# The value product with the low probabilities, issued behind the next head's scores

## The chip, the cores and the metric

The kernel runs on one core of a Trainium2 chip. The metric is the device time of a run in microseconds, the median of several runs. Before the change it is 1407.61 us, over 3 runs from 1406.30 to 1408.17.

## The reference, cut to what matters

The whole computation is two layers over 8 sequences of 128 tokens with 512 features; each adds a block to `x`. The first is two mixtures of low-rank experts one after the other. The second, which has nearly all the time, is grouped attention over a paged cache and then a third mixture of experts. The attention part:

```
q = rmsnorm(x Wq^T) -> rope      # 32 heads of 128
k = rmsnorm(x Wk^T) -> rope      # 8 heads of 128
v = x Wv^T                       # 8 heads of 128
k_all = [k_cache[block_table] (512 keys), k (128 keys)]      # v_all alike
scores = q . k_all * SCALE, masked beyond cache_seqlens
probs = softmax(scores)
o = probs . v_all
out = o Wo^T
```

Each key and value head serves 4 query heads.

## The kernel before, in words

**Split products.** Every product in full precision is three products in TensorE's faster float format: each operand is kept as a high part and a low part (the operand less its high part), and high times high, high times low, low times high are summed (`mm3`, L284 to L288). ScalarE makes the high parts (`hi`, L882), VectorE the low parts (`lo`, L969), GpSimd the low parts of the weights and of the cached values.

**Steps.** The attention is a loop of 64 steps, one for each pair of a key head and a sequence, and two steps' work stands beside each other. `body(i, prev, cur, nxt)` on each engine handles for step i: the softmax of its own four heads (`cur`), the values and the output product of step i-1 (`prev`), and the projections of step i+1 (`nxt`). `run` (L735) calls it for i from -1 to 64, with all three flags set from 1 to 62; step 63 has no `nxt`, step 64 only `prev`. Each engine works through its own queue in the order that `body` writes, and waits on semaphores.

**TensorE's order in a step (L1153).** Transposes of probability tile 1; scores of head 0; the query projection; value product of tile 0; transposes of tile 2; scores of head 1; value product of tile 1; transposes of tile 3; scores of head 2; value product of tile 2; transposes of tile 4; scores of head 3; the key and value projection; value products of tiles 3 and 4; transposes of the new queries and cached keys; transposes of tile 0 of the step's own probabilities; output product; transposes of the new keys.

**A value product** (`values`, L1125) is three matmuls for one tile of 128 keys into one bank: the high and the low part of the values by the high probabilities (L1134, L1135), then the high part of the values by the low probabilities (L1137). It waits for `hi_done` (ScalarE's copy `pt_hi`, L887) before the first and `lo_done` (VectorE's `pt_lo`, L974) before the third.

**Waits that matter here.** `turn` (L1092) waits until VectorE has read the block of transposes before last, whose bank it writes. `scores(i, h)` (L1111) waits for `maxed` of head h-2, whose two banks it writes. The masked maximum (L983) and `neg_top` (L990) on VectorE lead to ScalarE's exp (L891), and that to the normalisation (L1003, head 1 on ScalarE, L929). TensorE's `turn_probs(n, 0)` waits for the normalised heads.

**ScalarE's order in a step (L894).** `w_hi`; `pt_hi` of tile 1; exp 0; `q_raw`; `pt_hi` of tile 2; `v_hi`; `pt_hi` of tile 3; exp 1; `pt_hi` of tile 4; exp 2; scaling of head 1; exp 3; the new keys' and values' copy and squares; `ot_hi`; the queries', cached keys' and tile 0's high parts; the query squares.

**VectorE's order in a step (L1005).** `pt_lo` of tile 1; maximum of head 0, its normalisation; `q_a` (queries by cosines, L1018); `pt_lo` of tile 2; maxima of heads 1 and 2; `pt_lo` of tile 3; maximum of head 3; `pt_lo` of tile 4; normalisation of heads 2 and 3; `ot_lo`; the new keys' rotation; the low parts for queries, keys and tile 0; the sum into `att`.

**GpSimd's order in a step (L817).** `w_lo` (L808); `q_b` (L828) and the sum into `q_a` (L835); `v_lo` (L841); two gathers of the cache (L801); the keys' and queries' roots (L854 to L865); two gathers.

Of the kernel before, what the change touches and what calls it, by code (L numbers as in the profile page):

```python
# [42 lines left out]
KT = CACHE // P  # L43
# [68 lines left out]
def turn_no(i, j):  # L112


    return i.turned(j - QUERIES) if i.first else i.turned(j)
# [563 lines left out]
BANK_S, BANK_T, BANK_O, BANK_P = 0, 4, 6, 7  # L679
# [4 lines left out]
def attention(nc, t, ps, cst, prob, ahead, w_hi, w_lo, x1_split, rope_tab, mask_tab, att):  # L684
    ident = cst[:, C_ID:C_ID + P]
    with ExitStack() as ctx:
# [18 lines left out]
        v_hi, v_lo = pair("v_hi", [P, KT + 1, P], F32R), pair("v_lo", [P, KT + 1, P], F32R)  # L705
        top, neg_top = sb("top", [P, QPK]), sb("neg_top", [P, QPK])
        den, inv = sb("den", [P, QPK]), sb("inv", [P, QPK])
        pt_hi, pt_lo = pair("pt_hi", [P, DM], F32R), pair("pt_lo", [P, DM], F32R)
# [5 lines left out]
        q_done, kv_done, s_done, turned, kc_turned, kn_turned, pv_done, o_done = (  # L714
            sem(n) for n in ("q_done", "kv_done", "s_done", "turned", "kc_turned", "kn_turned", "pv_done", "o_done"))
# [362 lines left out]
        @block.tensor  # L1078
        def _(pe):
            def group_base(m):  # L1080

                base = ((m.times(1) // SEQS) % 2) * GW
                return base if isinstance(base, int) else pe.snap(base)

            def project(n, base, at, width, out, done):
                for c in range(CT):
                    x = xs[n.parity][:, c * P:c * P + P], xs[n.parity][:, DM + c * P:DM + c * P + P]
                    w = [part[:, ds(base + (at + c * width), width)] for part in (w_hi, w_lo)]
                    ins = mm3(pe, out, x, w, c == 0, c == CT - 1)
                ins.then_inc(done, 1)  # L1090

            def turn(i, j, blocks):  # L1092

                no = turn_no(i, j)
                if i.first:
                    pe.wait_ge(lo_done, no)
                else:
                    pe.wait_ge(lo_done, no - 1)
                bank = BANK_T + j % 2
                for n, block_ap in enumerate(blocks):  # L1100
                    ins = pe.transpose(ps[:, bank, n * P:n * P + P], block_ap, ident)  # L1101
                ins.then_inc(turned, 1)

            def turn_probs(i, j):

                if j == 0:
                    pe.wait_ge(normed, i.times(3, 0))
                    pe.wait_ge(normed_1, i.times(1, 0))
                turn(i, j, [prob[:, 1 - i.parity, h, j * P:j * P + P] for h in range(QPK)])

            def scores(i, h):  # L1111
                if h == 0:
                    pe.wait_ge(lo_done, turn_no(i.plus(-1), QUERIES) + 1)
                    pe.wait_ge(kc_lo_done, i.times(1, 1))
                if not (isinstance(i.trip, int) and i.off == 0 and h < 2):
                    pe.wait_ge(maxed, i.times(4, h - 1))
                q = slice(h * P, h * P + P)
                for a in range(2):
                    out, k = ps[:, BANK_S + 2 * (h % 2) + a, 0:KEYS // 2], slice(a * KEYS // 2, (a + 1) * KEYS // 2)
                    if h == 0 and a == 1:  # L1120
                        pe.wait_ge(kn_lo_done, i.times(1, 1))
                    ins = mm3(pe, out, (qt_hi[:, q], qt_lo[:, q]), (kt_hi[:, k], kt_lo[:, k]), True, True)
                ins.then_inc(s_done, 1)

            def values(i, j):  # L1125

                v = 1 - i.parity
                if j == 0:
                    pe.wait_ge(v_lo_done, i.times(1, 0))
                    if not (isinstance(i.trip, int) and i.off == 1):  # L1130
                        pe.wait_ge(o_lo_done, i.times(1, -1))
                out, p_hi, p_lo = ps[:, BANK_O, :], pt_hi[j % 2][:, :], pt_lo[j % 2][:, :]
                pe.wait_ge(hi_done, turn_no(i, j) + 1)
                pe.matmul(out, v_hi[v][:, j, :], p_hi, start=(j == 0), stop=False)  # L1134
                pe.matmul(out, v_lo[v][:, j, :], p_hi, start=False, stop=False)  # L1135
                pe.wait_ge(lo_done, turn_no(i, j) + 1)
                pe.matmul(out, v_hi[v][:, j, :], p_lo, start=False, stop=(j == KT)).then_inc(pv_done, 1)  # L1137

            def output_hi(base):

                for h in range(QPK):
                    at = base + (QW + KVW + h * DM)
                    for part in (w_hi, w_lo):
                        pe.matmul(ps[:, BANK_P, :], ot_hi[:, h * P:h * P + P], part[:, ds(at, DM)], start=(h == 0 and part is w_hi), stop=False)

            def output_lo(base):

                for h in range(QPK):
                    ins = pe.matmul(ps[:, BANK_P, :], ot_lo[:, h * P:h * P + P], w_hi[:, ds(base + (QW + KVW + h * DM), DM)],
                                    start=False, stop=(h == QPK - 1))  # L1150
                return ins

            def body(i, prev, cur, nxt):  # L1153
                n = i.plus(1)
                if nxt:
                    qkv_base = group_base(n)
                if prev:
                    o_base = group_base(i.plus(-1))
                    turn_probs(i, 1)
                if nxt:  # L1160
                    if not n.first:
                        pe.wait_ge(x_in[n.parity], n.half(n.parity) * 16)
                    if cur:
                        pe.wait_ge(w_lo_done, i.times(1, 6))
                    else:
                        pe.wait_ge(first_lo_done, 4)
                if cur:
                    scores(i, 0)
                if nxt:
                    if prev and not (isinstance(i.trip, int) and i.off == 1):  # L1170
                        pe.wait_ge(summed, i.times(1, -1))
                    project(n, qkv_base, 0, DM, ps[:, BANK_P, :], q_done)
                if prev:
                    values(i, 0)
                    turn_probs(i, 2)
                if cur:
                    scores(i, 1)
                if prev:
                    values(i, 1)
                    turn_probs(i, 3)  # L1180
                if cur:
                    scores(i, 2)
                if prev:
                    values(i, 2)
                    turn_probs(i, 4)
                if cur:
                    scores(i, 3)
                if nxt:
                    if not cur:
                        pe.wait_ge(first_lo_done, 5)  # L1190
                    pe.wait_ge(q_copied, n.times(1, 1))
                    project(n, qkv_base, QW, 2 * P, ps[:, BANK_P, 0:2 * P], kv_done)
                if prev:
                    values(i, 3)
                    values(i, 4)
                if nxt:
                    pe.wait_ge(q_roped, n.times(1, 1))
                    turn(i, QUERIES, [q_a[:, h * P:h * P + P] for h in range(QPK)])
                    pe.wait_ge(kv_in[n.parity], n.half(1) * 16 * KT)
                    if cur:  # L1200
                        pe.wait_ge(maxed, i.times(4, 3))
                    for j in range(KT):
                        ins = pe.transpose(ps[:, BANK_KC, j * P:j * P + P], kv[n.parity][:, j, 0:P], ident)
                    ins.then_inc(kc_turned, 1)
                if prev:
                    if nxt:
                        pe.wait_ge(kv_copied, n.times(1, 1))
                    elif not cur:
                        pe.wait_ge(summed, i.times(1, -1))
                    pe.wait_ge(w_lo_done, (i.times(1, 7) if nxt else STEPS + SEQS - 1))  # L1210
                if cur:
                    turn_probs(n, 0)
                if prev:
                    pe.wait_ge(o_hi_done, i.times(1, 0))
                    output_hi(o_base)
                if nxt:
                    pe.wait_ge(k_roped, n.times(1, 1))
                    pe.transpose(ps[:, BANK_KN, SPARE], k_a[:, :], ident).then_inc(kn_turned, 1)
                if prev:
                    pe.wait_ge(o_lo_done, i.times(1, 0))  # L1220
                    output_lo(o_base).then_inc(o_done, 1)

            run(pe, body)


# [262 lines left out]
```

## Time and profile before

| | |
|---|---|
| median of 3 runs | 1407.61 us |
| span of the profiled execution | 1402.1 us |
| around the span, by the median | 5.5 us |
| TensorE matmuls | 1310.0 us busy, 93% |
| TensorE weight loads | 1074.7 us, 77% |
| VectorE | 1134.7 us, 81% |
| ScalarE | 847.9 us, 60% |
| GpSimd | 846.5 us, 60% |
| granted TensorE clock, mean | 0.985 |

The profiled execution's own time is its span and what lies around it; a time of its own beside the span is not given, so the median of the three runs, whose ends are 1.9 us apart, stands for it: 1407.61 us beside a span of 1402.1. Busy matmul time overstates TensorE, as matmuls are pipelined and overlap in the rows. The loop of the attention fills most of the span, from about 120 to 1340 us.

### The profile page before, as it was taken

The numbers are of one execution on the slowest core, as the hardware profiler recorded it, in microseconds if no ns is written. First come the engines' busy times: TensorE is split into PE (matmuls) and PEld (weight loads), VectorE is DVE, ScalarE is ACT, GpSimd is POOL, SyncE is SP. The second block draws the span as 40 slices with busy tenths as digits, with TensorE's granted clock in tenths as the row PEclk, the third lists the DMA queues.
The fourth block names the chain that finished last, engine by engine and source line by source line (L and its number), as shares of the span: only waits on it lengthen the run. The fifth ranks groups of instructions, "written<-read, shape, count | busy, mean of one in ns | idle before, by whom it ended". The sixth has DMA issues, their size and how long they took to land. (4 is left out here: it accounts for less than half of the span.)

```text
span 1402.1 us, 28460 instructions
## 1 busy us (share of the span) xinstructions
PE 1310.0 (93%) x7280; PEld 1074.7 (77%) x7280; DVE 1134.7 (81%) x2469; ACT 847.9 (60%) x2123; POOL 846.5 (60%) x982
## 2 busy tenths in 40 slices
PE   5976999999999999999999999999999999999969
PEld 4765878778887877788787878878777777878747
DVE  6455888888888888888888888888888887889754
ACT  5224666676666667666666766666666666666610
POOL 3307666666666666667666666666666666666220
PEclk9997999999999999999999999999999999999989
DMA  7244333322333333233333323333332333332041
GB/s 280 97 136 134 109 112 112 103 96 90 108 108 112 112 103 99 88 107 108 112 112 103 98 89 107 108 112 112 103 102 87 109 105 112 112 103 76 6 124 61
DMA packets 77268, 149.61 MB, mean 107 GB/s; under 512 B 10816, under 2 KB 31680, under 8 KB 76992
## 3 DMA queue, kind: packets, MB, share of 16 engines
q1 hardware_dynamic: 64960, 115.80, 25.5%
q0 software_dynamic: 12288, 33.57, 7.5%
q8 instruction: 10, 0.16, 0.0%
q14 instruction: 10, 0.08, 0.0%
HBM read 138.32 MB, written 11.01 MB: 107 GB/s over the span
## 5 line engine op out<-in xcount | busy, mean ns | idle before, releaser
L891 ACT ACTIVATE prob<-prob,neg_top,r_q 128x640 f32<-128x640 f32 x256 | 235.7, 921 | 327.8 <-DVE neg_top L990 326.4
L801 POOL DMA_INDIRECT kv<-in_kv,rows x256 | 264.0, 1031 | 107.3 <-issue 54.5
L974 DVE TENSOR_TENSOR pt_lo<-ps,pt_hi 128x512 fp32r<-128x512 f32 x320 | 218.7, 683 | 31.8 <-ACT pt_hi L887 31.5
L983 DVE CUSTOM_DVE_ANT_0 prob<-ps,mask 128x640 f32<-128x640 f32 x256 | 207.6, 811 | 7.3 <-PE ps L288 2.9
L1101 PE MATMUL ps<-cst,prob 128*128 128x128 f32 x1280 | 195.6, 275 | 2.7 <-DVE prob L1003 2.2
L887 ACT ACTIVATE pt_hi<-ps 128x512 fp32r<-128x512 f32 x320 | 188.7, 590 | 12.1 <-PE ps L1101 11.4
L286 PE MATMUL ps<-w_hi,xs 128*128 (+1 forms) x512 | 181.2, 354 | 13.9 <-DVE w_lo L966 12.0
L1101 PEld LDWEIGHTS ps<-cst,prob 128*128 128x128 f32 x1280 | 154.5, 140 | 45.4 <-DVE prob L1003 11.4
L286 PE MATMUL ps<-kt_hi,qt_hi 128*128 128x320 f32 x512 | 181.5, 354 | 4.1 <-DVE top L983 3.3
L287 PE MATMUL ps<-w_lo,xs 128*128 (+1 forms) x512 | 175.0, 342 | 0.0
L288 PE MATMUL ps<-w_hi,xs 128*128 (+1 forms) x512 | 174.8, 341 | 0.0
L990 DVE TENSOR_TENSOR neg_top<-top,neg_r_q 128x1 f32<-128x1 f32 x256 | 158.6, 620 | 19.5
L1137 PE MATMUL ps<-pt_lo,v_hi 128*128 128x512 f32 x320 | 139.3, 435 | 36.0 <-DVE pt_lo L974 36.0
L288 PE MATMUL ps<-kt_hi,qt_lo 128*128 128x320 f32 x512 | 158.7, 310 | 0.0
L287 PE MATMUL ps<-kt_lo,qt_hi 128*128 128x320 f32 x512 | 158.6, 310 | 0.0
L828 POOL TENSOR_TENSOR q_b<-q_raw,rope 128x512 f32<-128x512 f32 x64 | 86.7, 1354 | 107.8 <-ACT q_raw L911 107.8
L1137 PEld LDWEIGHTS ps<-pt_lo,v_hi 128*128 128x128 f32 x320 | 59.9, 187 | 97.5 <-DVE pt_lo L974 89.4
L286 PEld LDWEIGHTS ps<-w_hi,xs 128*128 128x128 f32 x512 | 98.7, 193 | 37.9 <-issue 17.0
L1135 PE MATMUL ps<-pt_hi,v_lo 128*128 128x512 f32 x320 | 126.9, 396 | 0.0
L1134 PE MATMUL ps<-pt_hi,v_hi 128*128 128x512 f32 x320 | 125.9, 393 | 0.0
L835 POOL TENSOR_TENSOR q_a<-q_a,q_b 128x256 f32<-128x256 f32 x128 | 90.6, 728 | 42.1 <-DVE q_a L1018 41.8
L1018 DVE TENSOR_TENSOR q_a<-q_raw,rope 128x512 f32<-128x512 f32 x64 | 111.4, 1740 | 5.4 <-issue 2.8
(241 smaller groups left out, 3073.8 us busy)
## 6 DMA issues: line engine op xcount, KB each, us to landing
xs<-x_split SPq DMA_DIRECT2D x64, 512.0 KB, 3.3
mask<-mask_tab SPq DMA_DIRECT2D x64, 320.0 KB, 3.9
w_raw<-in_att_w SPq DMA_DIRECT2D x63, 320.0 KB, 2.9
rope<-rope_tab SPq DMA_DIRECT2D x64, 256.0 KB, 3.6
kv<-in_kv,rows POOLq DMA_INDIRECT x256, 3.0
prob<-in_att_w SPq DMA_DIRECT2D x1, 2560.0 KB, 12.9
mask_tab<-mask_part SPq DMA_DIRECT2D x8, 320.0 KB, 2.2
x<-in_x SPq DMA_DIRECT2D x2, 1024.0 KB, 8.2
```

What stands on the lines that cost most here:

```text
L286: pe.matmul(out, lhs[0], rhs[0], start=start, stop=False)
L287: pe.matmul(out, lhs[0], rhs[1], start=False, stop=False)
L288: return pe.matmul(out, lhs[1], rhs[0], start=False, stop=stop)
L801: pool.indirect_dma_start(kv[p][:, j, :], None, t["kv"], bass.IndirectOffsetOnAxis(ap=rows[p][:, j:j + 1], axis=0)).then_inc(kv_in[p], 16)
L887: act.activation(out, ps[:, bank, 0:width], ACT.Copy).then_inc(hi_done, 1)
L891: act.activation(prob[:, i.parity, h, :], prob[:, i.parity, h, :], ACT.Exp, bias=neg_top[:, h:h + 1], scale=r_q[i.parity][:, h:h + 1], acc ...
L974: dve.tensor_tensor(out, ps[:, bank, 0:width], hi_part.bitcast(F32), ALU.subtract).then_inc(lo_done, 1)
L983: dve.tensor_tensor_reduce(prob[:, p, h, :].rearrange("p (a k) -> p a k", a=2), ps[:, BANK_S + 2 * (h % 2):BANK_S + 2 * (h % 2) + 2, 0:KEY ...
L990: dve.tensor_tensor(neg_top[:, h:h + 1], top[:, h:h + 1], neg_r_q[p][:, h:h + 1], ALU.mult).then_inc(biased, 1)
L1101: ins = pe.transpose(ps[:, bank, n * P:n * P + P], block_ap, ident)
L1135: pe.matmul(out, v_lo[v][:, j, :], p_hi, start=False, stop=False)
L1137: pe.matmul(out, v_hi[v][:, j, :], p_lo, start=False, stop=(j == KT)).then_inc(pv_done, 1)
```

## The change

In each step, `values` is cut in two. `values_hi` issues the two products with the high probabilities, `values_lo` the one with the low probabilities and its wait. TensorE then issues the scores of the next head between the two, for tiles 0, 1 and 2. The transposes of the tile two further on, which stood ahead of those scores, stand behind them and behind `values_lo`. For tile 3 the key and value projection is between the two halves; for tile 4, the transposes of the new queries. No instruction is added or removed, and the other engines' code is as it was.

```diff
-            def values(i, j):
+            def values_hi(i, j):
...
-                out, p_hi, p_lo = ps[:, BANK_O, :], pt_hi[j % 2][:, :], pt_lo[j % 2][:, :]
                 pe.wait_ge(hi_done, turn_no(i, j) + 1)
-                pe.matmul(out, v_hi[v][:, j, :], p_hi, start=(j == 0), stop=False)
-                pe.matmul(out, v_lo[v][:, j, :], p_hi, start=False, stop=False)
+                for part in (v_hi, v_lo):
+                    pe.matmul(ps[:, BANK_O, :], part[v][:, j, :], pt_hi[j % 2][:, :], start=(j == 0 and part is v_hi), stop=False)
+
+            def values_lo(i, j):
+
                 pe.wait_ge(lo_done, turn_no(i, j) + 1)
-                pe.matmul(out, v_hi[v][:, j, :], p_lo, start=False, stop=(j == KT)).then_inc(pv_done, 1)
+                pe.matmul(ps[:, BANK_O, :], v_hi[1 - i.parity][:, j, :], pt_lo[j % 2][:, :],
+                          start=False, stop=(j == KT)).then_inc(pv_done, 1)
...
                 if prev:
-                    values(i, 0)
+                    values_hi(i, 0)
+                if cur:
+                    scores(i, 1)
+                if prev:
+                    values_lo(i, 0)
                     turn_probs(i, 2)
-                if cur:
-                    scores(i, 1)
-                if prev:
-                    values(i, 1)
+                    values_hi(i, 1)
+                if cur:
+                    scores(i, 2)
+                if prev:
+                    values_lo(i, 1)
                     turn_probs(i, 3)
-                if cur:
-                    scores(i, 2)
-                if prev:
-                    values(i, 2)
+                    values_hi(i, 2)
+                if cur:
+                    scores(i, 3)
+                if prev:
+                    values_lo(i, 2)
                     turn_probs(i, 4)
-                if cur:
-                    scores(i, 3)
+                    values_hi(i, 3)
                 if nxt:
...
                     project(n, qkv_base, QW, 2 * P, ps[:, BANK_P, 0:2 * P], kv_done)
                 if prev:
-                    values(i, 3)
-                    values(i, 4)
+                    values_lo(i, 3)
+                    values_hi(i, 4)
+                    if not nxt:
+                        values_lo(i, 4)
                 if nxt:
                     pe.wait_ge(q_roped, n.times(1, 1))
                     turn(i, QUERIES, [q_a[:, h * P:h * P + P] for h in range(QPK)])
+                    if prev:
+                        values_lo(i, 4)
```

## Rows read from the trace of the kernel before

**Rows 1.** Windows: stretch; busy us (x count) of PE, PEld, DVE, ACT, POOL; granted clock; DMA.
```profile
656.00:1297.00 641.00, 619.45 (x3538) 513.12 (x3537) 552.50 (x1193) 425.98 (x1088) 428.18 (x511) 1.00 0.32 103
```
**Rows 2.** Groups of TensorE: line, shape, count; busy us, mean ns; idle before, releaser.
```profile
L1137 PE MATMUL ps<-pt_lo,v_hi 128*128 128x512 f32 x320 | 139.3, 435 | 36.0 <-DVE pt_lo L974 36.0
```
**Rows 3.** Timeline of GpSimd: start us, us, engine, line; first and last of 61.
```profile
165.79 1.56 POOL L808 TENSOR_TENSOR w_lo<-w_raw,w_hi 128x640 f32 x1
...
1297.22 1.57 POOL L808 TENSOR_TENSOR w_lo<-w_raw,w_hi 128x640 fp32r<-128x640 f32 x1
```
**Rows 4.** Timeline of the exceptional step: TensorE, VectorE, ScalarE, TensorE.
```profile
635.02 0.60 PE L1101 MATMUL ps<-cst,prob 128*128 128x128 f32 x4
...
640.73 0.69 DVE L1018 TENSOR_TENSOR q_a<-q_raw,rope 128x512 f32<-128x512 f32 x1
...
644.91 0.60 ACT L887 ACTIVATE pt_hi<-ps 128x512 fp32r<-128x512 f32 x1 [0.46 <-PE ps L1101]
...
652.80 0.60 PE L1101 MATMUL ps<-cst,prob 128*128 128x128 f32 x4
```
**Rows 5.** Timeline of VectorE, one usual step.
```profile
716.12 1.78 DVE L1018 TENSOR_TENSOR q_a<-q_raw,rope 128x512 f32<-128x512 f32 x1
...
718.43 0.81 DVE L983 CUSTOM_DVE_ANT_0 prob<-ps,mask 128x640 f32<-128x640 f32 x1
...
724.11 0.55 DVE L1003 TENSOR_SCALAR prob<-prob,inv 128x640 f32<-128x640 f32 x1
...
731.51 1.69 DVE L990 TENSOR_TENSOR neg_top<-top,neg_r_q 128x1 f32<-128x1 f32 x1
```
**Rows 6.** Timeline of ScalarE, the same step.
```profile
719.56 0.93 ACT L891 ACTIVATE prob<-prob,neg_top,r_q 128x640 f32<-128x640 f32 x1 [2.04 <-DVE neg_top L990]
...
720.48 0.58 ACT L887 ACTIVATE pt_hi<-ps 128x512 fp32r<-128x512 f32 x1
721.05 0.93 ACT L891 ACTIVATE prob<-prob,neg_top,r_q 128x640 f32<-128x640 f32 x1
...
722.74 0.92 ACT L891 ACTIVATE prob<-prob,neg_top,r_q 128x640 f32<-128x640 f32 x1
...
724.83 0.59 ACT L887 ACTIVATE qt_hi<-ps 128x512 fp32r<-128x512 f32 x1
725.31 0.60 ACT L946 ACTIVATE kt_hi<-ps 128x512 fp32r<-128x512 f32 x1
```
**Rows 7.** Timeline of GpSimd, the same step.
```profile
727.77 0.19 POOL L863 TENSOR_SCALAR rms_q<-ssq_q 128x4 f32<-128x4 f32 x1 [1.59 <-ACT sq L954]
...
731.61 1.56 POOL L808 TENSOR_TENSOR w_lo<-w_raw,w_hi 128x640 f32 x1
```
**Rows 8.** Timeline of TensorE, the same step.
```profile
714.62 0.39 PE L286 MATMUL ps<-kt_hi,qt_hi 128*128 128x320 f32 x1
...
715.58 0.39 PE L1134 MATMUL ps<-pt_hi,v_hi 128*128 128x512 f32 x1
...
716.28 0.60 PE L1101 MATMUL ps<-cst,prob 128*128 128x128 f32 x4
716.64 0.39 PE L286 MATMUL ps<-kt_hi,qt_hi 128*128 128x320 f32 x1
...
717.83 0.40 PE L1135 MATMUL ps<-pt_hi,v_lo 128*128 128x512 f32 x1
718.56 0.51 PE L1137 MATMUL ps<-pt_lo,v_hi 128*128 128x512 f32 x1 [0.34 <-DVE pt_lo L974]
718.90 0.60 PE L1101 MATMUL ps<-cst,prob 128*128 128x128 f32 x4
719.30 0.41 PE L286 MATMUL ps<-kt_hi,qt_hi 128*128 128x320 f32 x1
...
720.29 0.28 PE L286 MATMUL ps<-w_hi,xs 128*128 x1
...
724.72 0.66 PE L1101 MATMUL ps<-cst,prob 128*128 128x128 f32 x4
```

More of the change, by code:

```diff
@@ L1173, in body @@
                 if prev:
-                    values(i, 0)
-                    turn_probs(i, 2)
+                    values_hi(i, 0)
                 if cur:
@@ L1178, in body @@
                 if prev:
-                    values(i, 1)
-                    turn_probs(i, 3)
+                    values_lo(i, 0)
+                    turn_probs(i, 2)
+                    values_hi(i, 1)
                 if cur:
@@ L1183, in body @@
                 if prev:
-                    values(i, 2)
-                    turn_probs(i, 4)
+                    values_lo(i, 1)
+                    turn_probs(i, 3)
+                    values_hi(i, 2)
                 if cur:
                     scores(i, 3)
+                if prev:
+                    values_lo(i, 2)
+                    turn_probs(i, 4)
+                    values_hi(i, 3)
                 if nxt:
```

## The prediction

> **What bounds the kernel now.** I read the windows first, for where the time lies and at what clock; then TensorE's groups, for what it waits for; then one step of the attention loop on each engine, to see who waits for whom. The reader should see this. Between 656 and 1297 us TensorE shows work for 619.45 of 641 us at a granted clock of 1.00, the upper level, 2.4 GHz [rows 1]. It looks like the bound. But the product with the low probabilities (L1137) stands 36.0 us idle for VectorE's `pt_lo`, over 320 of them [rows 2]. These waits are what the change goes for.
>
> The period of the loop comes from the `w_lo` subtractions on GpSimd, one a step: from 165.79 to 1297.22 us there are 61, so 60 steps in 1131.43 us, 18.86 us each [rows 3]. TensorE alone would be quicker. In one exceptional step, from the first transposes at 635.02 to those at 652.80, it has no wait for `pt_lo`, and takes 17.78 us [rows 4]. So some 1.08 us a step are TensorE waiting, and another loop has the period. I call the end of head 1's masked maximum T. It starts at 718.43 and takes 0.81, so T is 719.24 [rows 5]. The loop, from there:
> - ScalarE: exp of head 1 at 719.56, the copy `pt_hi` of key tile 4 at 720.48, exp of head 2 at 721.05, exp of head 3 at 722.74 [rows 6]. It waits nowhere for longer than 0.1 us.
> - The exp of head 3 is followed, in ScalarE's order, by the copies and squares that GpSimd's mean of squares waits for at 727.77, and then by GpSimd's last two gathers and `w_lo` at 731.61 [rows 7].
> - VectorE's `neg_top` of the next head 0 starts at 731.51 and ends at 733.20, with that `w_lo` (731.61 and some 1.57) [rows 3, 5, 7]. After it come exp 0, `q_a`, `pt_lo` of tile 2, and the next T.
>
> A side branch runs from the normalised head 3 through TensorE's next transposes and output products to that `neg_top`, and comes in within 0.1 us of the `w_lo`. Beside it nothing in this loop waits for TensorE today. TensorE's two stalls a step (tiles 2 and 4) are room that the loop leaves it.
>
> **The change part by part.** It adds and removes no instruction, no transfer and no semaphore; SyncE's and GpSimd's queues keep their order. Only TensorE's order changes: in each step a score head now stands ahead of the last product of the tile before it and of the next block of transposes.
>
> *The stalls that go.* Unstalled, the three products of a tile take 0.70 us (715.58 to 716.28), so one takes 0.23 and a high pair 0.47 [rows 8]. At tile 2 the second high product starts at 717.83, the low one at 718.56 in place of 718.06, and the transposes follow at 718.90, after 0.34 in place of 0.23 [rows 8]: 0.5 and 0.1, 0.6 us; tile 4 is alike. 1.08 us a step is thus the ceiling of the gain, and `pt_lo` is covered in the new order: behind head 3's scores (0.96 to 0.99 us [rows 8]) and behind the queries' transposes.
>
> *What is late next.* Head 3's scores need T, because they overwrite the bank that head 1's maximum reads. In the old order they start at 719.30 [rows 8], T and 0.06: just released. In the new order TensorE reaches them early. Today head 1's scores start at 714.62, behind a low product (0.23) and a block of transposes (0.36, 716.28 to 716.64 [rows 8]), so they now start at 714.03. From there: scores 0.96, low 0.23, transposes 0.36, high 0.47, scores 0.96, low 0.23, transposes 0.36, high 0.47, together 4.04, so 718.07. It waits to 719.30 again: the stall of tile 2 has only moved, at 1.2 us.
>
> *What is moved behind it.* The transposes of tile 4, at 718.90 today, had started 0.34 us before T and ended (0.60 long) at 719.50, when ScalarE was still in exp 1: the copy `pt_hi` of tile 4 began at 720.48 the moment ScalarE was free [rows 6, 8]. In the new order they stand behind head 3's scores and tile 2's low product. From T: 0.06 to the release, 0.99 for the scores (719.30 to 720.29) and some 0.07 more of restart after a stall (a low product's 0.34 against 0.23 above shows 0.1), 0.23 for the low product, 0.60 for the transposes, 0.03 to ScalarE: the copy starts at T+1.98. In ScalarE's queue exp 2, the scaling of head 1 and exp 3 stand behind it. A copy gives way to the next work after 0.48 (724.83 to 725.31 [rows 6]), so exp 2 starts at T+2.46 in place of T+1.81 (721.05): 0.65 us later. That cover is gone, and this is the term that decides. That ScalarE does wait there when TensorE is late is shown by the exceptional step: the copy at 644.91 waited 0.46 us for TensorE's transposes [rows 4].
>
> *Who passes the 0.65 on.* Exp 3 (0.65 later) leads to `w_lo` without a wait that could take it up, and to the normalised head 3 (724.11 and 0.55, so 724.66), for which TensorE's next transposes at 724.72 are waiting already [rows 5, 8]. TensorE would be there at T+1.1, and today's 4.43 from 720.29 to 724.72, less tile 4's stall 0.6, plus 0.59 moved: at T+5.5, 724.8, against a head that is now ready at 725.3. So TensorE gets a second stall of 0.5 us, and both sides of the loop close 0.65 later.
>
> *The rest of the moves* I take at nothing. `pt_hi` of tiles 2 and 3 come later by 0.1 and 1.0 us, but `pt_lo` of tile 2 stands behind `q_a` (716.12 and 1.78, so 717.9, just ahead of the maximum at 718.43) [rows 5], and exp 1 waits for T; the scores of heads 1 and 2 come earlier than VectorE takes them; tile 4's low product, behind the queries' transposes, ends before ScalarE reaches `ot_hi`. Should one of these be just uncovered, it costs 0.1 us a step.
>
> *The sum.* The steps with both a head in softmax and a head in values are 1 to 63, so 63 x 0.65 = 41 us on the profiled span of 1402.1; what lies around the span is 5.5 us by the median 1407.6 of the three runs, and I leave that as it is. 1402.1 + 41 + 5.5 = 1448.6, forecast **1448 us**. Bounds of the term: without restart and wake, and with the shorter scores, exp 2 is at T+2.33, 0.52 later; with a release after 0.12 us and the copy held for its whole 0.60, T+2.65, 0.84. That is 33 to 53 us, 1440 to 1460. I take the middle, since the rows for restart and pitch are of this very place.
>
> The trace says that TensorE is not the blocker, though it is busy 619.45 of 641 us [rows 1]. The Trainium skill, page "Perfetto Trace Analysis", section "Optimization Strategies", says that where the matmul engine idles for others, those engines are to be optimised. By that rule an edit of TensorE's order alone brings nothing, 1407.6; the rows of ScalarE above say more, that it costs.
>
> **Rivals.**
> 1. *TensorE is the bound after all* (the other side). The place is ScalarE's copy of tile 4. If transposes came in time for it (by 720.48), or ScalarE had 0.7 us of room behind it, the stalls would simply go: 17.78 in place of 18.86 a step, 61 steps, 66 us, 1342. For it: 36.0 us of waits on L1137. Against it: the transposes would end at T+1.95, and ScalarE needs them at T+1.24.
> 2. *VectorE's and GpSimd's products change places.* `q_a` takes 1.78 us at 716.12 beside GpSimd's `q_b`, but 0.69 in the exceptional step [rows 4, 5]. If it came to run first in every step, T would be 1.09 earlier, the net -0.44 a step: 27 us, 1381. Both start from exp 0, which the change doesn't touch; nothing shows a cause for a flip. The Trainium skill, page "SBUF — State Buffer", section "SBUF: two separate sides", calls the port pair of these two engines an exclusive lock that goes to whichever starts first. The two durations of `q_a` agree with a lock; `neg_top`, begun 0.10 us ahead of `w_lo` and yet ending with it, does not look like first come.
> 3. *Room that I don't see takes the delay up*: some wait of the loop under 0.1 us in the rows shown is larger in fact. All of it hidden: 1407. Half of it: 0.3 a step, 1427.
>
> **How the numbers follow.** Forecast 0.80; rival 1 0.06; rival 2 0.04; rival 3 0.05 whole and 0.05 half. Slower by over 0.2% (2.8 us, about what can be told from no change) is 0.85, faster 0.10, within 0.2% 0.05. The range holds the forecast with its bounds and a margin of 0.03 us a step on either side: 1438 to 1462; it leaves out the rivals, which hold 0.20 together.
>
> **What would show it.** Right: the period about 19.5 us; L1137's idle time near nothing; in its place head 3's scores waiting about 1.2 us for `top`, and transposes of `prob` waiting 0.5 us for the normalised head; ScalarE's tile 4 copy waiting about 0.7 us for TensorE; exp 1 to exp 2 growing from 1.49 to 2.15 us. Wrong: if exp 2 keeps its distance to exp 1, or if `q_a` shrinks to 0.69.

## The result

The changed kernel takes 1440.62 us (median of 4 runs, 1438.07 to 1441.81); the kernel before beside it takes 1406.95 (4 runs). The ratio is 1.0235, with a 95% interval of 1.0215 to 1.0256: slower by 33 us, 30 to 36 by the interval. The profiled execution took 1441.81 us, with a span of 1440.0. The forecast was 1448, its range 1438 to 1462.

The first view of the kernel after is TensorE's groups (line, shape, count; busy us, mean ns; idle before, releaser), and behind it two rows of its waits (engine, line, releaser: us in total, times, longest).

```profile
L286 PE MATMUL ps<-kt_hi,qt_hi 128*128 128x320 f32 x512 | 170.6, 333 | 77.4 <-DVE top L983 76.6 <-DVE kt_lo L1053 0.8
L1101 PE MATMUL ps<-cst,prob 128*128 128x128 f32 x1280 | 195.5, 275 | 22.8 <-DVE prob L1003 21.8 <-issue 0.9
L1139 PE MATMUL ps<-pt_lo,v_hi 128*128 128x512 f32 x320 | 131.6, 411 | 0.5 <-DVE pt_lo L974 0.5
```

```profile
ACT pt_hi L887 <- PE ps L1101: 90.6, 135, 4.2
PE ps L286 <- DVE top L983: 76.6, 61, 3.3
```

The wait for `pt_lo` is gone: 36.0 us before [rows 2], 0.5 now. In its place TensorE waits 76.6 us for the masked maximum, 61 times, and 21.8 us for the normalised head. The row to stop at is the first of the waits. ScalarE's `pt_hi` now waits 90.6 us for TensorE's transposes; that sum was 11.4 before. Summed by place in the order, 37 us of it (63 waits) are the copy of tile 4, behind exp 1. Some 45 us more (66 waits) lie ahead of exp 1, which waits for head 1's maximum in any case. In this part of a usual step nobody waited for TensorE before; now ScalarE does.

One usual step of the kernel after, by engine (start us, us, engine, line), answers to rows 5 to 8. First VectorE:

```profile
733.67 1.79 DVE L1018 TENSOR_TENSOR q_a<-q_raw,rope 128x512 f32<-128x512 f32 x1
...
735.99 0.81 DVE L983 CUSTOM_DVE_ANT_0 prob<-ps,mask 128x640 f32<-128x640 f32 x1
...
741.86 0.16 DVE L996 RECIPROCAL inv<-den 128x1 f32<-128x1 f32 x1 [0.32 <-ACT prob L891]
742.06 0.62 DVE L1003 TENSOR_SCALAR prob<-prob,inv 128x640 f32<-128x640 f32 x1
...
749.61 1.69 DVE L990 TENSOR_TENSOR neg_top<-top,neg_r_q 128x1 f32<-128x1 f32 x1
```

TensorE, the same step:

```profile
735.17 0.39 PE L1134 MATMUL ps<-pt_hi,v_lo 128*128 128x512 f32 x1
...
736.86 0.42 PE L286 MATMUL ps<-kt_hi,qt_hi 128*128 128x320 f32 x1 [1.29 <-DVE top L983]
...
737.84 0.40 PE L1139 MATMUL ps<-pt_lo,v_hi 128*128 128x512 f32 x1
738.07 0.60 PE L1101 MATMUL ps<-cst,prob 128*128 128x128 f32 x4
...
742.73 0.66 PE L1101 MATMUL ps<-cst,prob 128*128 128x128 f32 x4 [0.34 <-DVE prob L1003]
```

ScalarE, the same step:

```profile
737.12 0.92 ACT L891 ACTIVATE prob<-prob,neg_top,r_q 128x640 f32<-128x640 f32 x1 [1.38 <-DVE neg_top L990]
...
738.71 0.60 ACT L887 ACTIVATE pt_hi<-ps 128x512 fp32r<-128x512 f32 x1 [0.57 <-PE ps L1101]
739.21 0.91 ACT L891 ACTIVATE prob<-prob,neg_top,r_q 128x640 f32<-128x640 f32 x1
...
740.83 0.91 ACT L891 ACTIVATE prob<-prob,neg_top,r_q 128x640 f32<-128x640 f32 x1
```

GpSimd, the first and the last of the 61 `w_lo` and the one that ends this step:

```profile
167.22 1.57 POOL L808 TENSOR_TENSOR w_lo<-w_raw,w_hi 128x640 f32 x1
...
749.70 1.57 POOL L808 TENSOR_TENSOR w_lo<-w_raw,w_hi 128x640 f32 x1
...
1332.07 1.56 POOL L808 TENSOR_TENSOR w_lo<-w_raw,w_hi 128x640 fp32r<-128x640 f32 x1
```

Read them from T, the end of head 1's maximum: 735.99 + 0.81 = 736.80. Head 3's scores are released at T+0.06 after 1.29 us of idleness. The transposes of tile 4 follow at T+1.27 and the copy starts at T+1.91; it started at T+1.24 before [rows 5, 6]. Exp 2 starts at T+2.41 instead of 1.81, exp 3 at T+4.03 instead of 3.50. The period is (1332.07 - 167.22) / 60 = 19.41 us, before 18.86 [rows 3]. That is 0.56 a step and 33.4 us over the 60 periods. The medians are 33.7 us apart. The two profiled spans differ by 37.9: the other 4.5 us lie ahead of the first of these `w_lo` and behind the last, 1.4 and 3.1. Spans and medians need not agree closer than that, as the profiled execution of the kernel before was a short one: with the 1.8 us that lie around the span of every execution that lists both, it took 1403.9 us, 3 under its median.

### The profile page after: what moved, and what is told of

It reads as the page before. It is cut to its first block and busy times, and to the rows that moved or that the text cites. A ratio compares the mean times of both kernels' runs of the same rounds, so it can differ in the third digit from the quotient of the medians.

```text
span 1440.0 us, 28460 instructions
## 1 busy us (share of the span) xinstructions
PE 1291.4 (90%) x7280; PEld 1074.6 (75%) x7280; DVE 1143.8 (79%) x2469; ACT 847.9 (59%) x2123; POOL 846.8 (59%) x982
## 5 line engine op out<-in xcount | busy, mean ns | idle before, releaser
L887 ACT ACTIVATE pt_hi<-ps 128x512 fp32r<-128x512 f32 x320 | 190.2, 594 | 90.6 <-PE ps L1101 90.6
L286 PE MATMUL ps<-kt_hi,qt_hi 128*128 128x320 f32 x512 | 170.6, 333 | 77.4 <-DVE top L983 76.6
L1101 PE MATMUL ps<-cst,prob 128*128 128x128 f32 x1280 | 195.5, 275 | 22.8 <-DVE prob L1003 21.8
L286 PEld LDWEIGHTS ps<-kt_hi,qt_hi 128*128 128x128 f32 x512 | 96.6, 189 | 110.0 <-DVE top L983 103.1
L1134 PE MATMUL ps<-pt_hi,v_hi 128*128 128x512 f32 x320 | 142.5, 445 | 0.0
L1139 PE MATMUL ps<-pt_lo,v_hi 128*128 128x512 f32 x320 | 131.6, 411 | 0.5 <-DVE pt_lo L974 0.5
L1018 DVE TENSOR_TENSOR q_a<-q_raw,rope 128x512 f32<-128x512 f32 x64 | 115.5, 1805 | 5.3 <-issue 3.0
L996 DVE RECIPROCAL inv<-den 128x1 f32<-128x1 f32 x256 | 40.3, 157 | 96.2 <-ACT prob L891 96.1
```

The lines of the kernel that those rows point to most:

```text
L286: pe.matmul(out, lhs[0], rhs[0], start=start, stop=False)
L887: act.activation(out, ps[:, bank, 0:width], ACT.Copy).then_inc(hi_done, 1)
L1134: pe.matmul(ps[:, BANK_O, :], part[v][:, j, :], pt_hi[j % 2][:, :], start=(j == 0 and part is v_hi), stop=False)
L1139: pe.matmul(ps[:, BANK_O, :], v_hi[1 - i.parity][:, j, :], pt_lo[j % 2][:, :], start=False, stop=(j == KT)).then_inc(pv_done, 1)
```

## The experiments

The theories: A, ScalarE's copy of tile 4 comes late, because its transposes stand behind scores that wait for T, and exp 2 and exp 3 are behind it in ScalarE's order. B, what costs is TensorE's own wait for T. C, the later transposes of tiles 2 and 3.

### e1: split kept, tile 4's transposes ahead of head 3's scores

```diff
                     values_hi(i, 2)
+                    turn_probs(i, 4)
                 if cur:
                     scores(i, 3)
                 if prev:
                     values_lo(i, 2)
-                    turn_probs(i, 4)
                     values_hi(i, 3)
...
+                    dve.wait_ge(pv_done, i.times(5, -2))
                     lo(i, 4, pt_lo[0][:, :], DM, pt_hi[0][:, :])
```

> The kernel after, with the transposes of tile 4 ahead of head 3's scores (VectorE's pt_lo of tile 4 now waits for the product that reads the buffer, long done). The split of the value products stays everywhere. Theory A (ScalarE's copy of tile 4 comes late, and exp 2 and exp 3 with it): the copy is on time again, exp 2 is back at 1.80 us after head 1's maximum (T), the period at 18.86, 1407 us. Rival B (what counts is TensorE's own wait for head 1's maximum, 1.2 to 1.3 us a step, that early arrival brings): that wait stays at about 1 us, so does the loss, 1435 to 1441. Rival C (the later transposes of tiles 2 and 3): stays at 1440.

Measured: 1405.3 us, ratio to the kernel before 0.999 (0.9967 to 1.0013). All of the loss is gone with this one move. Rows of VectorE and ScalarE of e1, one step:

```profile
719.50 0.81 DVE L983 CUSTOM_DVE_ANT_0 prob<-ps,mask 128x640 f32<-128x640 f32 x1
...
721.55 0.58 ACT L887 ACTIVATE pt_hi<-ps 128x512 fp32r<-128x512 f32 x1
722.12 0.93 ACT L891 ACTIVATE prob<-prob,neg_top,r_q 128x640 f32<-128x640 f32 x1
```

T is 720.31, the copy starts at T+1.24 without a wait, exp 2 at T+1.81, as before the change. C is out for this loop, as the transposes of tiles 2 and 3 are as late as in the kernel after. For B the run says less: TensorE now waits ahead of tile 4's transposes, 0.30 us for `pt_lo`, and 0.33 for the normalised head, and not 1.2 us for T. These 0.6 us of waits cost nothing either, but it is e2 that decides on B.

### e2: the kernel before, tile 4's transposes alone behind head 3's scores

```diff
                     values(i, 2)
-                    turn_probs(i, 4)
                 if cur:
                     scores(i, 3)
+                if prev:
+                    turn_probs(i, 4)
```

> The kernel before, with one thing moved: the transposes of tile 4 stand behind head 3's scores, without a value product between. Theory A: the copy starts at T+1.67 (T+1.91 in the kernel after, less one product of 0.24), exp 2 at T+2.17 in place of 1.80, exp 3 some 0.33 late, 62 steps: 20 us slower, 1427. Rivals B and C: TensorE's idle time hardly changes and tiles 2 and 3 are as before, so 1407.

Measured: 1427.75 us, ratio 1.0153 (1.0133 to 1.0174), 22 us slower. With no split at all, this move alone brings two thirds of the loss, where B expected none. B's premise was a little off, as TensorE does wait for T here, but only 0.24 us a step, beside 0.40 for `pt_lo`. In the kernel after the wait for T is 1.29. So the wait for T is five times as long there, and the loss only one and a half times (33 us beside 22), while the lateness of the copy goes with the loss. This is what speaks against B. Rows of VectorE, ScalarE and GpSimd of e2:

```profile
708.17 0.81 DVE L983 CUSTOM_DVE_ANT_0 prob<-ps,mask 128x640 f32<-128x640 f32 x1
...
710.66 0.60 ACT L887 ACTIVATE pt_hi<-ps 128x512 fp32r<-128x512 f32 x1 [0.39 <-PE ps L1101]
711.16 0.91 ACT L891 ACTIVATE prob<-prob,neg_top,r_q 128x640 f32<-128x640 f32 x1
...
165.31 1.56 POOL L808 TENSOR_TENSOR w_lo<-w_raw,w_hi 128x640 f32 x1
...
1316.50 1.56 POOL L808 TENSOR_TENSOR w_lo<-w_raw,w_hi 128x640 fp32r<-128x640 f32 x1
```

T is 708.98, the copy at T+1.68, exp 2 at T+2.18: one product (0.23) earlier than in the kernel after. The period is 19.19 us, 0.33 above before. So dose and answer go together in this loop: a copy at T+1.24, 1.68 and 1.91 gives periods of 18.86, 19.19 and 19.41.

### e3: the kernel after, tile 2 in the old order

```diff
                     values_hi(i, 2)
+                    values_lo(i, 2)
+                    turn_probs(i, 4)
                 if cur:
                     scores(i, 3)
                 if prev:
-                    values_lo(i, 2)
-                    turn_probs(i, 4)
                     values_hi(i, 3)
```

> The kernel after, but with tile 2 as before: its low product directly behind its high ones, then the transposes of tile 4, then head 3's scores. Tiles 0, 1, 3 and 4 stay split, the transposes of tiles 2 and 3 stay late. Theory A: 1407, period 18.86. Rival C (the transposes of tiles 2 and 3): 1440. Rival B: TensorE waits for pt_lo of tile 2 instead, some 0.8 us, so most of the loss stays, 1425 to 1435.

Measured: 1407.2 us, ratio 0.9991 (0.9967 to 1.0015). The other tiles' split and the later transposes of tiles 2 and 3 cost and bring nothing in this loop. This is what A forecast. TensorE's waits for `pt_lo` of tile 2, 0.38 us by the middle one of 61, are half of what B had put there and cost nothing.

### e4: the loop itself, `w_lo` out of `neg_top`'s way

e4 has TensorE's order of before. Only GpSimd's queue is changed.

```diff
-                if cur and nxt:
-                    split_w(i.plus(SEQS))
                 if nxt:
                     pool.wait_ge(q_copied, n.times(1, 1))
...
                     ins.then_inc(q_roped, 1)
+                if cur and nxt:
+                    split_w(i.plus(SEQS))
                 if cur:
                     pool.wait_ge(v_hi_done, i.times(1, 1))
```

> TensorE's order as before; on GpSimd, the w_lo subtraction moves from the head of a step to behind the sum into q_a, ahead of v_lo. Theory A has the period in a loop ScalarE - GpSimd - VectorE, in which neg_top of head 0 stands 1.6 us beside w_lo. With w_lo gone from there, exp 0, q_a, T come up to 1.4 us earlier, and TensorE's 17.78 us a step are the floor: between 1342 and 1400, since w_lo may now meet neg_top of heads 1 or 2. If TensorE were the bound: 1407. Slower, if w_lo and v_lo in a row hold neg_top of head 2 by more than 1.4 us.

Measured: 1398.18 us, ratio 0.9948 (0.9929 to 0.9966). It is faster, but by 7 to 8 us and at the slow end of the forecast. Rows of VectorE, GpSimd and TensorE:

```profile
710.51 0.16 DVE L990 TENSOR_TENSOR neg_top<-top,neg_r_q 128x1 f32<-128x1 f32 x1
...
712.75 0.69 DVE L1018 TENSOR_TENSOR q_a<-q_raw,rope 128x512 f32<-128x512 f32 x1 [0.17 <-ACT q_raw L911]
...
712.80 1.80 POOL L826 TENSOR_TENSOR q_b<-q_raw,rope 128x512 f32<-128x512 f32 x1 [3.39 <-ACT q_raw L911]
...
705.97 0.33 PE L1218 MATMUL ps<-cst,k_a 128*128 128x128 f32 x1 [0.72 <-DVE k_a L1049]
```

`neg_top` of head 0 takes 0.16 us instead of 1.69: that hold is gone. `q_a` takes 0.69 instead of 1.78 [rows 5], but here the hold has only changed sides: GpSimd's `q_b`, which starts 0.05 us behind `q_a`, takes 1.80 us, where before it took 1.29 and started 0.05 ahead. VectorE is free earlier all the same. But now TensorE waits, 0.7 to 1.0 us a step, for the rotated new keys: GpSimd computes their root behind two gathers. The old loop had hidden this one.

### e5: and the keys' root ahead of the second gather

```diff
-                        gather(m, range(KT - 2))
+                        gather(m, range(1))
...
+                if more and cur:
+                    gather(m, range(1, 2))
+                if nxt:
                     pool.wait_ge(q_squared, n.times(1, 1))
```

> TensorE's order as before, w_lo later as in e4, and GpSimd's first pair of gathers cut in two: one ahead of the keys' root, one behind it. In e4 no product waits for pt_lo any more, and TensorE waits 0.7 to 0.9 us a step for the rotated keys, which wait for GpSimd's root behind two gathers. With one gather less ahead of it the keys come 1.3 us earlier, that wait goes, and TensorE's own 17.8 to 18.0 us a step are left: 0.8 us x 62 less than e4's 1398, 1345 to 1355. Rival: the gather that moves holds the queries' root, and so neg_top, by what it frees: 1390 to 1400.

Measured: 1323.0 us, ratio 0.938 (0.933 to 0.943): 6.2% faster than the kernel before, and the best version of the study. It beats the lower end of what was expected. TensorE's group for the low product, and the first and the last `w_lo` of 61:

```profile
L1139 PE MATMUL ps<-pt_lo,v_hi 128*128 128x512 f32 x320 | 127.0, 397 | 1.7 <-DVE pt_lo L976 1.7
```

```profile
171.14 1.56 POOL L808 TENSOR_TENSOR w_lo<-w_raw,w_hi 128x640 f32 x1
...
1222.27 1.56 POOL L808 TENSOR_TENSOR w_lo<-w_raw,w_hi 128x640 fp32r<-128x640 f32 x1
```

The period is 17.52 us. Between 200 and 1220 us TensorE's rows show only two waits, of 0.37 us each, so as far as the rows tell TensorE's own work now sets the period. The waits for `pt_lo` are 1.7 us in all, with the old order of TensorE: the waits that the change set out to remove go when the other loop is opened. The floor is 0.3 below the 17.78 that I took from the exceptional step [rows 4]; TensorE's rows of that step show no wait either, so where its 0.3 us are stays open.

### e9: the cut gathers alone

The kernel before with e5's edit of the gathers and `w_lo` where it was.

> The kernel before with only GpSimd's first pair of gathers cut in two, as in e5; w_lo stays at the head of the step. The loop over w_lo holds the same work, so theory A: the period stays 18.86 and the time 1400 to 1410; the gain of e5 needs w_lo out of neg_top's way first. Rival: the keys' rotation is what TensorE waits for in every order: 1350 or so.

Measured: 1407.73 us, ratio 1.0031 (1.0013 to 1.0049), so no gain and 0.3% lost. The two GpSimd edits bring 0.5% and nothing alone and 6.2% together; each frees what the other bound hides.

### e6 and e7: TensorE's orders in the open loop

e6 is e5 with TensorE's order of the kernel after, e7 is e5 with that of e1.

> As e5 on GpSimd, with TensorE's order of the kernel after. Here TensorE's two waits for pt_lo are gone without the split, so the split has nothing left to gain. Theory A: the transposes of tile 4 stand 5.7 us behind tile 0's product in place of 4.7, so ScalarE's copy, exp 2, exp 3 and the normalised head 3 come some 0.7 us later, and TensorE waits for them: 0.5 to 0.7 us a step, 30 to 43 us above e5, 1375 to 1395. Rival (the cost of the change hangs on the wait for head 1's maximum, which is early here): same as e5 within 5 us.

> As e5 on GpSimd, with TensorE's order of e1 (value products split, transposes of tile 4 ahead of head 3's scores). Theory A: the copy is on time, so e5's time within 5 us, 1345 to 1355; the split as such is neutral. Rival (the split itself, or the later transposes of tiles 2 and 3, cost in a loop that TensorE bounds): nearer to e6.

Measured: e6 1353.3 us (ratio 0.9628, 0.9607 to 0.9648), 30 above e5. e7 1366.29 us (0.9718, 0.9697 to 0.9739), 43 above e5, where A said the same time.

For e6 A had the number, but not by its mechanism. ScalarE and VectorE in one step of e5 and then in one of e6: exp 0, `q_a`, head 1's maximum, exp 3.

```profile
709.58 0.92 ACT L893 ACTIVATE prob<-prob,neg_top,r_q 128x640 f32<-128x640 f32 x1 [1.78 <-DVE neg_top L992]
...
711.39 0.69 DVE L1020 TENSOR_TENSOR q_a<-q_raw,rope 128x512 f32<-128x512 f32 x1
...
712.76 0.81 DVE L985 CUSTOM_DVE_ANT_0 prob<-ps,mask 128x640 f32<-128x640 f32 x1
...
718.01 0.92 ACT L893 ACTIVATE prob<-prob,neg_top,r_q 128x640 f32<-128x640 f32 x1
```

```profile
704.63 0.92 ACT L893 ACTIVATE prob<-prob,neg_top,r_q 128x640 f32<-128x640 f32 x1 [1.69 <-DVE neg_top L992]
...
706.34 1.78 DVE L1020 TENSOR_TENSOR q_a<-q_raw,rope 128x512 f32<-128x512 f32 x1
...
708.70 0.81 DVE L985 CUSTOM_DVE_ANT_0 prob<-ps,mask 128x640 f32<-128x640 f32 x1
...
713.59 0.91 ACT L893 ACTIVATE prob<-prob,neg_top,r_q 128x640 f32<-128x640 f32 x1
```

From T to exp 3 are 4.44 us in e5 and 4.08 in e6, and the copy of tile 4 stands at T+1.96 in both. So nothing is lost behind T. What is longer is the way from exp 0 to T, 3.99 us in e5 and 4.88 in e6. There `q_a` takes 1.78 us in 59 of e6's 64 steps, in e5 in 2, and ScalarE's copy of tile 2 waits 1.33 us for its transposes, in e5 0.38. Both would have head 1's maximum start at about the same time; which of them counts was not separated.

In e7 A fails outright. `neg_top`'s groups in e5 and e7, and VectorE, GpSimd and ScalarE of e7 around one of its long steps:

```profile
L992 DVE TENSOR_TENSOR neg_top<-top,neg_r_q 128x1 f32<-128x1 f32 x256 | 76.0, 297 | 19.5
```

```profile
L992 DVE TENSOR_TENSOR neg_top<-top,neg_r_q 128x1 f32<-128x1 f32 x256 | 110.8, 433 | 19.5
```

```profile
715.98 0.60 ACT L889 ACTIVATE pt_hi<-ps 128x512 fp32r<-128x512 f32 x1 [1.40 <-PE ps L1104]
...
717.91 1.57 POOL L808 TENSOR_TENSOR w_lo<-w_raw,w_hi 128x640 f32 x1
...
718.08 1.42 DVE L992 TENSOR_TENSOR neg_top<-top,neg_r_q 128x1 f32<-128x1 f32 x1
```

ScalarE's copy of tile 2 waits 1.40 us for transposes that stand behind head 1's scores; head 1's maximum, behind `pt_lo` of tile 2 in VectorE's order, ends late; and `neg_top` starts at 718.08 inside `w_lo` and is held to its end, 1.42 us. This happens in 32 of the steps, every second one, and the period alternates between 18.98 and 17.39. That is theory C after all, in the open loop.

### e8: all transposes ahead of the scores, split kept

Against e7, in TensorE's order. (VectorE's `pt_lo` of tiles 2 and 3 also waits for the product that reads its buffer, as that of tile 4 does in e1 and e7; those lines are left out here.)

```diff
                     values_hi(i, 0)
+                    turn_probs(i, 2)
                 if cur:
                     scores(i, 1)
                 if prev:
                     values_lo(i, 0)
-                    turn_probs(i, 2)
                     values_hi(i, 1)
+                    turn_probs(i, 3)
                 if cur:
                     scores(i, 2)
                 if prev:
                     values_lo(i, 1)
-                    turn_probs(i, 3)
                     values_hi(i, 2)
                     turn_probs(i, 4)
```

> e7 was 43 us slower than e5, where theory A said the same time. Theory A2: the lateness of any transposes costs once GpSimd's loop is open. In e7 tile 2's stand behind head 1's scores; pt_hi and pt_lo of tile 2 and head 1's maximum, behind them in ScalarE's and VectorE's order, come 0.8 us late, and in every second step neg_top of head 1 then starts inside w_lo and is held 1.4 us. Here the products stay split but the transposes of tiles 2, 3 and 4 all stand ahead of the scores (VectorE's pt_lo waits for the product that reads its buffer). A2: e5's time, 1318 to 1330. Rival D (the split of the products itself costs when TensorE is the bound): stays near e7, 1355 to 1370.

Measured: 1331.32 us, ratio 0.9481 (0.9465 to 0.9497), 35 us better than e7 and 8 above e5, a little outside what A2 allowed. No `neg_top` is above 0.9 us. The lateness of the transposes is thus nearly all of e7's cost, and not the split; which of tiles 2 and 3 weighs how much was not separated. e6 has all three sets late. The 8 us that are left go with another meeting of the two engines, in every second step. VectorE and GpSimd of e8:

```profile
714.47 1.29 POOL L826 TENSOR_TENSOR q_b<-q_raw,rope 128x512 f32<-128x512 f32 x1 [1.95 <-ACT q_raw L913]
...
714.52 1.79 DVE L1020 TENSOR_TENSOR q_a<-q_raw,rope 128x512 f32<-128x512 f32 x1
```

`q_a` takes 1.79 us here and 0.69 in the next step, and these steps last 17.94 and 17.40 us. That the one makes the other is argued from the rows, not shown.

## Why the prediction was right, and where it was off

*The bound.* Right: the period was in the loop over exp, `w_lo` and `neg_top`, and TensorE's stalls were room in it. e1 and e3 shift TensorE's waits about with no effect; e4 and e5 open the loop from GpSimd's side, and the waits for `pt_lo` vanish. The ceiling of 1.08 us a step was too low: the prediction's own two stalls of 0.6 make 1.2, and e5 reached 1.34.

*The term that decides* had the right place and was too large. The copy was forecast at T+1.98 and came at T+1.91: the 0.07 for a restart after the stall was not there, since the scores took 0.98 from start to start, stall or not. Exp 2 was forecast 0.65 later and came 0.60 later. From exp 2 to exp 3 I carried the 0.65 on unchanged, and this is the step that failed most: exp 3 came only 0.53 to 0.58 later. The distance had been 1.69 us [rows 6] and is 1.62 now. It fits that exp 3 stood by for `neg_top` of head 3 before, which ended at 722.70, 0.04 ahead of it, and no longer does; that was not tested. With 0.56 in place of 0.65 a step, 63 steps make 35 us in place of 41; the spans, with the steps at both ends, differ by 37.9. That is 3.1 us of the 8.0 by which 1448.6 lies above the median of 1440.62. Another 3.7 are the 5.5 us around the span: the kernel after shows 1.8 there, and the 5.5 set a median beside the span of a shorter execution. The last 1.2 are the profiled execution's distance above the median of its own kernel. So the steps lost less than forecast, and the sum held nearly half of the miss in a term that has nothing to do with the change.

*Who passes the 0.65 on.* The way over `w_lo` did, with the smaller size. The way over the normalised head 3 took part of it up: its normalisation starts at T+5.26 after and T+4.87 before [rows 5], 0.39 later. VectorE had not waited for exp 3 there before and now waits 0.32 us. So this side had some room, where the prediction saw none.

*What is late next.* Right: head 3's scores are released at T+0.06, the idle row says 1.29 (forecast 1.2), and the second stall at the normalised head is there with 0.34 (forecast 0.5, too long by the room just named).

*The rest of the moves at nothing.* Right in this loop (e3), and wrong as a general statement: e7 shows that tile 2's transposes have room only while GpSimd's loop holds VectorE.

*The rivals.* Rival 1 was priced 0.3 us a step too low, as e5 shows, and its mechanism did not occur. Rival 2 did not occur either: `q_a` is 1.79 us as before. The short `q_a` can be had, from GpSimd's order (e4, 0.69), and TensorE's order can take it away again (e6). Its price of 27 us no run shows: e4 has it together with the free `neg_top` and gains 7 to 8. Rival 3 occurred on a small scale, with the 0.07 us between exp 2 and exp 3. The rule of the Trainium skill, page "SBUF — State Buffer", section "SBUF: two separate sides", that the shared port pair is held by one instruction as a whole, agrees with `neg_top`'s 1.42 us inside `w_lo` in e7. That the first to start gets it is what `q_a` and `q_b` show: `q_a` 0.05 ahead takes 0.69 us (e4), and 0.05 behind 1.79 (e8). It is not what the rows of `neg_top` show: at 749.61 it starts 0.09 ahead of `w_lo` and still ends with it.

The rule on idle matmul engines (the Trainium skill, page "Perfetto Trace Analysis", section "Optimization Strategies") is borne out in one half: the engines that block TensorE brought 6.2% in e5. What the prediction drew from it for an edit of TensorE's order alone, 1407.6 us, came out in e1 and e3, and not in the change itself and e2, which cost 33 and 22 us.

## What to carry to other kernels

A stall on the busiest engine is worth something only if the loop that sets the period runs through it; divide the span of the loop by its steps, follow who waits for whom around one period, and price the move on the engines that this loop runs through. When work is moved behind a wait, look at what it feeds: here the products moved for free, and the transposes that went with them cost 33 us. Once a loop is opened, price every move again, since what had room may have none, and look at the rows even where the number fits, as in e6.

## What was not expected

- A VectorE operation of one element a partition (`neg_top`) costs 0.16 us, or 1.3 to 2.1 when it meets a GpSimd subtraction of 1.57. `q_a` costs 0.69 or 1.8, and GpSimd's `q_b` beside it 1.8 or 1.3: 0.05 us in their starts decide which. Moving one subtraction and one gather in GpSimd's queue freed 1.34 us a step (18.86 to 17.52), more than the 1.08 that I had thought TensorE waited.
- The holds come in every second step in e7 and e8, so the period alternates: 18.98 and 17.39 us in e7, 17.94 and 17.40 in e8. A single step read from such a trace misleads.
